# Half-loaded Toeplitz groups, completed by ScalarE, and a later kernel sum in a fused S4D and expert kernel

**Profile.** One profiled execution on the slowest core, in us unless ns is written; L12 is line 12 of the kernel. 1 busy time (PEld: TensorE's weight loads), 2 busy tenths in 40 slices (PEclk: granted clock), 3 DMA queues, 4 the chain that ended last, 5 costly groups with the idle time before them and its releaser, 6 DMA issues.

```text
span 1302.0 us, 25635 instructions
## 1 busy us (share of the span) xinstructions
PE 730.9 (56%) x8323; PEld 613.2 (47%) x8324; DVE 841.6 (65%) x1909; ACT 518.9 (40%) x1033; POOL 607.8 (47%) x786
## 2 busy tenths in 40 slices
PE   0006714689377938694769613553677888884000
PEld 0005614667376728673766403542466667663000
DVE  8997662649573866377646899762465667663383
ACT  1517770018600760068005932210344445442363
POOL 4171211417441654246333834877565540266684
PEclk9999856979697979797888855555798999998555
DMA  8500089992299519970893101111233442342122
GB/s 307 221 0 1 7 260 327 385 387 99 88 379 386 192 50 344 387 265 6 312 339 129 65 0 39 41 51 63 95 125 107 126 126 93 98 125 83 46 99 81
DMA packets 119536, 206.17 MB, mean 158 GB/s; under 512 B 18060, under 2 KB 41880, under 8 KB 118936
## 3 DMA queue, kind: packets, MB, share of 16 engines
q1 hardware_dynamic: 111256, 188.13, 40.5%
q0 software_dynamic: 8192, 16.79, 4.6%
HBM read 167.92 MB, written 36.96 MB: 157 GB/s over the span
## 4 chain that ended last, share of the span: by engine, by line
issue 31%; POOL 23%; PE 17%; DVE 14%; ACT 7%; another core or an unknown queue 6%; POOLq 1%; DMA 1%; SPq 0%; ACTq 0%; DVEq 0%
PE bank L979 8%; POOL zbuf L506 7%; POOL var L526 4%; PE bank L997 4%; POOL toep L577 3%; PE bank L924 1%; POOL mean_of L515 1%; PE bank L955 1%; ACT toep L670 1%; POOL rstd_of L482 1%; ACT hres L676 1%; DVE stats L1035 1%; PE bank L915 1%; POOL m L520 1%
## 5 line engine op out<-in xcount | busy, mean ns | idle before, releaser
L863 PE MATMUL bank<-zbuf,toep 128*128 128x128 f16 (+3 forms) x4096 | 194.0, 212 | 134.0 <-DVE zbuf L1179 80.1
L863 PEld LDWEIGHTS bank<-zbuf,toep 128*128 128x128 f16 x4096 | 188.2, 106 | 141.2 <-issue 71.6
L506 POOL TENSOR_TENSOR zbuf<-zbuf,w_cur 128x256 f32<-128x256 f32 x120 | 89.7, 748 | 211.7 <-DVE zbuf L1231 211.7
L563 POOL DMA_INDIRECT z_sorted<-toep x128 | 133.3, 1041 | 76.4 <-issue 31.0
L1231 DVE TENSOR_REDUCE zbuf<-bank 128x256 f32<-128x512 f32 x128 | 88.2, 689 | 117.4 <-PE bank L863 117.3
L979 PE MATMUL bank<-toep 128*128 128x256 f16 x1056 | 137.5, 282 | 44.8 <-issue 29.3
L896 PE MATMUL bank<-wo_cur,glu_work 128*128 128x256 f32 x512 | 136.4, 412 | 3.3 <-ACT glu_work L726 2.7
L726 ACT ACTIVATE glu_work<-bank,unscale_cur 128x512 f32<-128x512 f32 x64 | 42.6, 666 | 233.8 <-PE bank L883 233.8
L979 PEld LDWEIGHTS bank<-toep 128*128 x1056 | 97.9, 100 | 74.1 <-issue 59.8
L896 PEld LDWEIGHTS bank<-wo_cur,glu_work 128*128 128x128 f32 x512 | 97.4, 200 | 45.2 <-ACT glu_work L726 16.8
L482 POOL TENSOR_TENSOR rstd_of<-var,neg_half 128x16 f32<-128x16 f32 (+1 forms) x20 | 53.1, 2653 | 126.3 <-DVE var L1048 126.2
(11 more groups left out here) (238 smaller groups left out, 1602.0 us busy)
## 6 DMA issues: line engine op xcount, KB each, us to landing
toep<-kernels_dram SPq DMA_DIRECT2D x128, 1024.0 KB, 14.0
toep<-z_sorted SPq DMA_DIRECT2D x88, 128.0 KB
y_sorted<-toep SPq DMA_DIRECT2D x88, 128.0 KB
z_sorted<-ln_tmp SPq DMA_DIRECT2D x2, 3072.0 KB, 24.8
z_sorted<-ln_tmp SPq DMA_DIRECT2D x1, 5120.0 KB, 27.1
hres<-in_x SPq DMA_DIRECT2D x1, 4096.0 KB, 12.3
toep<-in_x SPq DMA_DIRECT2D x1, 4096.0 KB, 13.3
out<-hres SPq DMA_DIRECT2D x8, 512.0 KB, 2.6
```

Of the source, the lines that this page charges most:

```text
L506: G.tensor_tensor(y, y, w, ALU.mult).then_inc(s_yw, 1)
L563: nc.gpsimd.indirect_dma_start(out=z_sorted[SEG_OF[c]][:, :], out_offset=bass.IndirectOffsetOnAxis(ap=slot[:, k, t:t + 1], axis=0), in_=z_ ...
L863: last = MM(dst[:, d * (B // 4):, :], toep16[:, g % SLOTS, c, d * P:(d + 1) * P, k], z_conv[:, 0:QUADS - d * (B // 4), g * GROUP + c].rear ...
```

**Starting point.**

| | before |
|---|---|
| median of 3 runs | 1301.83 us (1300.06 to 1305.18) |
| the profiled execution's own time | 1303.86 us |
| its span | 1302.0 us |
| busy in the span: TensorE matmul, VectorE, ScalarE, GpSimd | 730.9, 841.6, 518.9, 607.8 us |
| matmuls of the convolution (line 863), all layers | 4096, 194.0 us busy |
| loads of Toeplitz groups | 128 of 1024 KB |

**Task.**

```python
K = 2.0 * jnp.einsum('hn,hnl->hl', C, jnp.exp(dtA[:, :, None] * l)).real
kf = jnp.fft.rfft(K, n=2 * Lz)
uf = jnp.fft.rfft(z, n=2 * Lz)
y = jnp.fft.irfft(uf * kf, n=2 * Lz)[..., :Lz]     # causal convolution per channel
y = y + z * D_skip[:, None]
y = jax.nn.gelu(y)
out = jnp.einsum('oh,bhl->bol', W, y) + bvec[None, :, None]
return out[:, :Hh] * jax.nn.sigmoid(out[:, Hh:])
```

**Patch.** Of the 20 groups that are loaded within a layer's convolution stage, 12 (groups 13, 15, 16, 18, 20, 21, 23, 25, 26, 28, 30, 31) are loaded by half. Since a row 64 further down holds the same taps 64 columns further left, a half of a matrix is a shifted copy of the other half. For two channels SyncE loads the lower 64 rows; for the other two ScalarE's queue loads the upper 64 rows without their zero columns, and SyncE the last 64 columns of the lower rows. ScalarE then copies the missing halves, one copy of 64 partitions for each pair of channels, and TensorE waits for both. A half-loaded group moves 512 KB. VectorE now makes the kernel sum after group 5, TensorE transposes it after group 9, ScalarE makes the table after its copies for group 16, and VectorE's bias lags 11 groups in place of 6.

```diff
+SUM_GROUP, TURN_GROUP, BIAS_LAG = 5, 9, 11
+HALF_P = P // 2
+HALF = [g for g in range(SLOTS, H // GROUP) if (g - SLOTS) % 5 in (1, 3, 4)]
...
+def toep_landed(layer, g):
+
+    counts = [16 * (3 if u in HALF else 1) for u in range(g % SLOTS, GROUPS, SLOTS)]
+    return layer * sum(counts) + sum(counts[:g // SLOTS + 1])
...
+        def toep_rows(layer, g, channels, row, n, first, width):
+
+            return bass.AP(kd, layer * (H * KROW * 2) + ((g * GROUP + channels[0]) * KROW + KPAD - (P - 1) + row + first) * 2,
+                           [[2, n], [KROW * 2, len(channels)], [1, 2 * width]])
...
-                    first = KPAD - (P - 1)
-                    src = bass.AP(kd, layer * (H * KROW * 2) + (g * GROUP * KROW + first) * 2,
-                                  [[2, P], [KROW * 2, GROUP], [1, 2 * L]])
-                    sp.dma_start(toep16[:, s].rearrange("p g l k -> p g (l k)"), src).then_inc(s_toep[s], 16)
+                    if g in HALF:
+
+                        sp.dma_start(toep_lines[HALF_P:P, s, 0:2], toep_rows(layer, g, (0, 1), HALF_P, HALF_P, 0, L)).then_inc(s_toep[s], 16)
+                        sp.dma_start(toep_lines[HALF_P:P, s, 2:4, 2 * (L - HALF_P):2 * L],
+                                     toep_rows(layer, g, (2, 3), HALF_P, HALF_P, L - HALF_P, HALF_P)).then_inc(s_toep[s], 16)
+                    else:
+                        sp.dma_start(toep_lines[:, s], toep_rows(layer, g, range(GROUP), 0, P, 0, L)).then_inc(s_toep[s], 16)
...
-                act.wait_ge(s_yb_ps, layer + 1)
-                A(y_bias.rearrange("p j h t -> p (j h) t"), bank[4].unsqueeze(2).to_broadcast([P, J * H, 4]), ACT.Copy).then_inc(s_yb, 1)
+                def load_upper(g):
+
+                    act.wait_ge(s_conv, layer * GROUPS + (GROUPS + g - SLOTS + 1))
+                    act.dma_start(toep_lines[0:HALF_P, g % SLOTS, 2:4, 2 * HALF_P:2 * L],
+                                  toep_rows(layer, g, (2, 3), 0, HALF_P, HALF_P, L - HALF_P)).then_inc(s_toep[g % SLOTS], 16)
+
+                def shift_rows(g):
+
+                    act.wait_ge(s_toep[g % SLOTS], toep_landed(layer, g))
+                    upper, lower = (toep_lines[rows, g % SLOTS] for rows in (slice(0, HALF_P), slice(HALF_P, P)))
+                    left, right = slice(0, 2 * (L - HALF_P)), slice(2 * HALF_P, 2 * L)
+                    A(upper[:, 0:2, right], lower[:, 0:2, left], ACT.Copy).then_inc(s_shift, 1)
+                    A(lower[:, 2:4, left], upper[:, 2:4, right], ACT.Copy).then_inc(s_shift, 1)
+
+                def bias_table():
+                    act.wait_ge(s_yb_ps, layer + 1)
+                    A(y_bias.rearrange("p j h t -> p (j h) t"), bank[4].unsqueeze(2).to_broadcast([P, J * H, 4]), ACT.Copy).then_inc(s_yb, 1)
+
+
+                for done in range(GROUPS):
+                    if done + SLOTS - 1 in HALF:
+                        load_upper(done + SLOTS - 1)
+                    if done + SLOTS - 6 in HALF:
+                        shift_rows(done + SLOTS - 6)
+                    if done == TURN_GROUP + 1:
+                        bias_table()
...
-                    users = len(range(g % SLOTS, GROUPS, SLOTS))
-                    pe.wait_ge(s_toep[g % SLOTS], (layer * users + g // SLOTS + 1) * 16)
+                    pe.wait_ge(s_toep[g % SLOTS], toep_landed(layer, g))
+                    if g in HALF:
+                        pe.wait_ge(s_shift, (layer * len(HALF) + HALF.index(g) + 1) * 2)
...
-                    if g == 1:
+                    if g == TURN_GROUP:
...
-                LAG, biased = 6, 0
+                LAG, biased = BIAS_LAG, 0
...
-                    if g == 1:
+                    if g == SUM_GROUP:
                         kernel_sum()
```

More of the change, by code:

```diff
@@ L142, in build @@
         y_flat = zbuf[:, :].rearrange("p (q h t) -> p q h t", h=H, t=4)
+        toep_lines = toep16.rearrange("p s g l k -> p s g (l k)")
         toep_flat = toep[:, 0:WORK_SLOTS].rearrange("p s g l -> p (s g l)")
@@ L314, in build @@
         s_var, s_rstd = sem("ln_var"), sem("ln_rstd")
+        s_shift = sem("toep_rows_shifted")
         s_toep = [sem(f"toep_loaded{s}") for s in range(SLOTS)]
```

**Effect.** Run time went up by 3.2%.

The kernel became slower: 1343.89 us median of 9 runs (1332.77 to 1348.93), beside 1302.49 us of 10 runs of the kernel before. The ratio is 1.0315, 95% interval 1.0288 to 1.0342, so some 41 us more.

A forecast was written before the change was run, and what follows sets the result against it. With loads off the path, ScalarE's copies, table and issues were to bound each convolution stage, the second layer's ending near 405 us instead of 411.5. Saving 6.5 us per layer, 26 us in all, gave 1276 us, range 1256 to 1297.

The forecast's parts named there:

- 14 MB instead of 20, or 38 us; the loads leave the path.: Convolution stage: halving 12 of 20 loaded groups cuts transfer from 54 us to 38 us, so loads no longer set the pace.
- ScalarE's copies: Convolution stage: 24 copies per layer at an estimated 1.67 us each, 40 us, ending near 403 us in the second layer.
- ScalarE's part of the sum: Second layer's stage: copies 40 us, bias table 1.9 us, load issues about 3 us; stage ends near 405 us, saving 6.5 us.
- 3 us for issuing loads: ScalarE, per stage: issuing the remaining loads costs about 3 us, at the 0.37 us minimum of SyncE's issues.
- The moved kernel sum: Start of each convolution stage: moving the kernel sum lets the first loads start some 4 us earlier.
- The strongest way to the other side: Each ScalarE issue blocks it 2.4 us; second layer's stage ends near 419 us, kernel about 1332 us; slower had chance 0.10.

**Why the prediction was wrong.**

The main cause of the slowdown is the place of the half loads in SBUF, the on-chip memory of 128 partitions (rows) that they write to. Each of them writes only partitions 0 to 63 or only 64 to 127, and lower rows alone moved at 139 to 145 GB/s there, where whole loads move at 387 GB/s. With all half loads moved to partitions 32 to 95 and sources, sizes, queues and copies kept, the kernel took 1273.31 us, where the kernel before took 1306.65 us on the same chip; as the change places them it is, by runs of their own, at 1.0315 of before instead of 0.974. The place alone is worth the difference of these ratios, 0.0575, or some 75 us. The stages say the same: 334.5 us in sum after the change, 259.2 us with partitions 32 to 95, and 292.8 us before.

- **"14 MB instead of 20, or 38 us; the loads leave the path."** This step failed. It priced the bytes of half loads at 387 GB/s, a rate that only whole 128-row loads had shown. In the second layer's stage the rate was 218 to 237 GB/s in the windows between 380 and 400 us, with the DMA engines as full as ever. A packet of 2048 B took about 245 ns instead of 92 ns when the lower rows moved alone. By these packet times a half-loaded group whose lower rows run alone takes 128 x (245 + 110 + 35) ns / 16 engines = 3.1 us of DMA time, a whole one 512 x 92 ns / 16 = 2.9 us: nothing is saved. Two 64-row halves on two queues mend this only in part. Side by side, their packets took 120 and 107 ns and moved at 292 GB/s together (measured with the small 256 B pieces left out). But ScalarE's queue often ran ahead: between 365 and 426 us no upper-row packet started in 27 of the 61 us, and there the lower rows moved alone or behind whole groups.
- **The page that bears on it.** The Trainium skill, page "SBUF — State Buffer", section "Door 1: The DMA port swizzle", says that partitions 0 to 63 reach 8 of 16 DMA ports and 64 to 127 the other 8. The 378 GB/s with partitions 32 to 95 agree with it; no record here shows a port itself. Its 196 GB/s for partitions 0 to 63, in transfers of 1 MiB, differ from the 139 to 145 GB/s for 64 to 127 here, and the measurement decides. In "Can I just issue two DMAs to hit both halves?" the page says that only one transfer over all 128 partitions reaches all ports; the rate of the 64 rows in 32 to 95 speaks against that. Read before the sum, the first of these sentences would have warned of the loss.
- **ScalarE's copies: right in the main.** The estimate was 1.67 us a copy, measured 1.695 us. ScalarE's part of the sum came true once the loads were fast: with partitions 32 to 95 it was busy 9.86 of 10 us, and the second layer's stage was 7.2 us shorter than before (61.8 and 69.0 us), where 6.5 us had been predicted. The whole kernel saved 33 us there, where 26 us had been predicted, since the other three stages gained more than the second (9.4 us in the first). One term of ScalarE's sum was wrong: 3 us for issuing loads. The issues ran beside the copies and cost it nothing that the trace shows. This was not the kernel that was changed, but it shows that the price of the loads was the term that decided.
- **The moved kernel sum: right.** The prediction let the first loads of a stage start some 4 us earlier. With the moved sum alone, and whole loads, the kernel took 1292.36 us, 14.3 us less than before, where four stages of 4 us make 16 us.
- **The strongest way to the other side came near the time, 1332 us, by luck.** It had ScalarE blocked for 2.4 us by each issue of a load. An issue took 0.607 us after the change, and in the kernel with partitions 32 to 95 the next copy started 0.02 us after the end of the one before it, in spite of the issues. With the copies left out the kernel still took 1326.21 us, so ScalarE was not the limit.
- **The small packets were a cost but not the cause.** With SyncE's small pieces (the last 64 columns, packets of 256 B) left out the kernel took 1327.7 us, and 2048 B packets of lower rows alone still took 245 to 248 ns.

The 75 us of the place, the 21 us of the small pieces and the 23 us of the copies are each what one edit gives back by itself; they overlap and do not add up. Why a lone half falls below two fifths of the rate of whole loads and not to one half stays open, as does the part of the small pieces' 21 us that their own packet time doesn't cover.

**What to carry to other kernels.**

A byte saved in a DMA is worth its time only if the smaller transfer keeps its rate, so price it by a transfer of the same shape and the same partitions. A DMA share near 1 says that the engines are occupied, not that they move data at full rate (here 387 GB/s at a share of 1.05, and 218 GB/s at 1.08), so read it together with GB/s. If a transfer has 64 rows, rows that straddle the middle (32 to 95) kept the full rate here, while rows of one half did not. Halving the columns and keeping all 128 rows was not tried.

**What the runs showed of the hardware that had not been expected.**

- 64 rows in partitions 64 to 127 alone: about 245 ns for a 2048 B packet; with 64 rows in 32 to 95, 2048 B packets took 93 ns on average, with queues, sizes and sources the same.
- The small packets feel it as well: a 256 B packet averaged 35 ns in the change's second stage and 18 ns with partitions 32 to 95.
- A DMA issue on ScalarE's queue runs beside its computation. In the kernel with partitions 32 to 95 the timeline of ScalarE (start us, us) has an issue of 0.61 us inside a copy, and the next copy starts 0.02 us after the one before it ended:

```profile
362.27 1.70 ACT L747 ACTIVATE toep<-toep 64x1792 f16<-64x1792 f16 x1
363.75 0.61 ACTq L739 DMA_DIRECT2D toep<-kernels_dram  x1
363.99 1.70 ACT L748 ACTIVATE toep<-toep 64x1792 f16<-64x1792 f16 x1
365.01 0.61 ACTq L739 DMA_DIRECT2D toep<-kernels_dram  x1
365.71 1.70 ACT L747 ACTIVATE toep<-toep 64x1792 f16<-64x1792 f16 x1
```
